# Feed-forward blocks: the low part of each activated chunk is computed on GpSimd instead of VectorE

## The chip, the cores and the metric

One Trainium2 chip, 8 cores. Each core runs the whole network on 2 of the 16 sequences (256 tokens of 256 numbers each), and no core talks to another. The metric is the device time of one execution in microseconds, that of the slowest core.

## What is computed

Four layers, each an attention block and a feed-forward block, each followed by a residual sum and a layer normalisation. The change touches the four feed-forward blocks alone. Cut to what matters they are:

```python
# hidden width 1024, 1024, 704, 688; x has 256 columns
side_a = x @ W_act          # in chunks of 128 hidden units
side_m = x @ W_mul
h      = act(side_a) * side_m      # silu, silu, sigmoid, silu
y      = h @ W_down
x      = layernorm(x + y)
```

The first block folds a Walsh-Hadamard transform into its weights, the second and third quantise their weights to three values, and the fourth takes its weights from a table of 16 entries by index.

## The kernel before

Every fp32 operand of a matrix product is kept as two numbers of the TensorE's rounded format: a high part (the rounded value) and a low part (what the rounding left over). So a product is done as high x high + high x low + low x high where the weights have two parts, and as weight x high + weight x low where the weights are exact (three values).

`ffn_block` (L582) runs four times; below the runs are called FFN 0, 1, 2 and 3. FFN 0 and 3 have weights in two parts (12 matmuls for a chunk's two sides, 6 for its down product), FFN 1 and 2 in one part (8 and 4). A block goes over 2 sequences b of M chunks m (M = 8, 8, 6, 6), and slot M*b + m is the unit of time in which its engines' programs are written. Numbered by slot, a chunk n passes through these steps:

- TensorE: `hidden_sides(n)` (L639) fills a PSUM bank, `down(n)` (L657) adds the chunk's down product. `down(n)` stands after `hidden_sides(n + 2)`, and it waits for the semaphore `h_lo`. The engine runs strictly in that order.
- ScalarE: `activate(n)` (L693) writes `acted`. Then, in the same slot, `h_to_hi(n - 1)` (L702) rounds the chunk before it.
- VectorE: `multiply(n)` (L735 or L737) writes `h32`, a ring of two, and so waits for `h_lo` of chunk n - 2. Then `h_to_lo(n - 1)` (L745) writes the low part, h32 minus the high part: 128x256 elements, both inputs and the output in SBUF.
- At slot m == 2 of the second sequence VectorE measures the first one (`measure`: L538 or L540, L545, L549), GpSimd computes the inverse root (`invert_root`, L558 and L561), and at m == 4 VectorE normalises (L568). At m == M - 1 VectorE writes the low part of the next sequence's transposed input (`xT_to_lo`, L725), which `hidden_sides` of that sequence waits for. At the end of a block measure, inverse root and normalisation of the second sequence follow one another.

Beside these steps each engine does, in every slot, a share of the preparation of later layers (`beside`), at the place in its order where `beside.<engine>` stands. `SplitWeights` copies high parts on ScalarE (L158) and subtracts low parts on VectorE (L163). `LookedUpWeights` looks table entries up, in 12 pieces c of 384 columns: GpSimd loads the indices (L448), compares them four times (L440) and stores the result (L465); ScalarE folds indices (L384) and writes leaves (L397); VectorE merges leaves (L419), seven merges for a piece. Its items are spread evenly over the slots, 17 of them over FFN 0, 15 over FFN 1, none over FFN 2 and 3. On GpSimd the first comparison of piece c waits until piece c - 2 is merged:

```python
        if k == 0:
            pool.wait_ge(self.loaded, 16 * (c + 1))
            if c >= 2:
                pool.wait_ge(self.merged, 7 * (c - 1))
```

VectorE does its merges two items later than the item that they belong to (`LAG = 2`). In FFN 0 the items fall so that GpSimd's first comparison of piece 9 stands in slot 4 and that of piece 10 in slot 11, while the merges that they wait for stand on VectorE in slots 5 and 12.

Of the kernel before, what the change touches and what calls it, by code (L numbers as in the profile page):

```python
# [32 lines left out]
SEQS = 16 // CORES  # L33
# [5 lines left out]
HI, LO = 0, 1  # L39
# [4 lines left out]
def wait(eng, sem, per, b, k):  # L44


    if per * b + k > 0:
        eng.wait_ge(sem, per * b + k)


def over_sequences(eng, body):

    for b in range(SEQS):
        body(b, b % 2, b == 0, b == SEQS - 1)
# [26 lines left out]
def f32(ap):  # L81

    return ap.bitcast(F32)
# [493 lines left out]
def of_chunk(scale, m):  # L577

    return scale[:, m:m + 1] if scale.shape[1] > 1 else scale[:]


def ffn_block(nc, name, x_all, consts, hidden, w, act_func, act_scale=None, mul_scale=None, down_scale=None, x_to=None, stored=None,  # L582
# [4 lines left out]
    parts, M = w["act"].shape[1], w["down"].shape[2]  # L587
# [3 lines left out]
    with ExitStack() as ctx:  # L591
# [3 lines left out]
        h32 = m_.sb("h32", [P, 2, TOK])  # L595
        h = m_.sb("h", [P, 2, M, TOK], F32R)
# [6 lines left out]
        h_hi, h_lo, down_done = m_.sem("h_hi"), m_.sem("h_lo"), m_.sem("down_done")  # L603
        block = ctx.enter_context(nc.Block())

        @block.sync
        def _(sp):
            for slot in range(SLOTS):
                beside.sync(sp, slot, SLOTS)
            if x_to is None:  # L610
                return
            for b in range(SEQS):
                norm.store(sp, b, x_to(b), stored)

            sp.wait_ge(stored, 16 * SEQS)
# [103 lines left out]
        @block.vector  # L719
        def _(dve):  # L720
            def xT_to_lo(b, par):


                dve.wait_ge(xT_hi, b + 1)
                dve.tensor_tensor(xT[:, par, LO], pT[:], f32(xT[:, par, HI]), ALU.subtract).then_inc(xT_lo, 1)  # L725

            def multiply(b, par, m):


                dve.wait_ge(acted_ready, M * b + m + 1)  # L730

                wait(dve, h_lo, M, b, m - 1)
                side = pH[(M * par + m) % BANKS][:, 1]
                if mul_scale is None:
                    step = dve.tensor_tensor(h32[:, m % 2], side, acted[:, m % 2], ALU.mult)  # L735
                else:
                    step = dve.scalar_tensor_tensor(out=h32[:, m % 2], in0=side, scalar=of_chunk(mul_scale, m),  # L737
                                                    in1=acted[:, m % 2], op0=ALU.mult, op1=ALU.mult)
                step.then_inc(h32_ready, 1)

            def h_to_lo(b, m):


                dve.wait_ge(h_hi, M * b + m + 1)
                dve.tensor_tensor(h[:, LO, m], h32[:, m % 2], f32(h[:, HI, m]), ALU.subtract).then_inc(h_lo, 1)  # L745

            def measure(b, par):


                dve.wait_ge(down_done, M * b + M)  # L750
                norm.add_and_measure(dve, b, par, pD[par][:], x_all[:, b], down_scale)

            def body(b, par, first, last):
                for m in range(M):
                    multiply(b, par, m)
                    if m >= 1:
                        h_to_lo(b, m - 1)
                    elif not first:
                        h_to_lo(b - 1, M - 1)
                    beside.vector(dve, M * b + m, SLOTS)  # L760
                    if m == 2 and not first:
                        measure(b - 1, 1 - par)
                    if m == 4 and not first:
                        norm.normalise(dve, b - 1, 1 - par)
                    if m == M - 1 and not last:
                        xT_to_lo(b + 1, 1 - par)

            xT_to_lo(0, 0)
            over_sequences(dve, body)
            h_to_lo(SEQS - 1, M - 1)  # L770
            measure(SEQS - 1, 1)
            norm.normalise(dve, SEQS - 1, 1)

        @block.gpsimd
        def _(pool):
            def body(b, par, first, last):
                for m in range(M):
                    beside.gpsimd(pool, M * b + m, SLOTS)
                    if m == 2 and not first:
                        norm.invert_root(pool, b - 1, 1 - par)  # L780

            over_sequences(pool, body)
            norm.invert_root(pool, SEQS - 1, 1)


# [1866 lines left out]
```

## Time and profile before

| | us |
|---|---|
| median of 3 runs | 697.5 (697.13 to 710.58) |
| the profiled execution, its own time | 696.81 |
| its span, slowest core (core 4) | 695.0 |
| spans of the 8 cores | 685.4 to 695.0 |
| busy in the span: PE / DVE / ACT / POOL | 534.9 / 424.3 / 298.2 / 153.7 |
| FFN 0, 1, 2, 3 in the span of core 4 (start to last instruction) | 208.6 to 257.3, 361.8 to 402.3, 495.0 to 526.1, 651.2 to 690.4 |

A timeline row gives start and length in us, engine (PE TensorE matmuls, PEld its weight loads, DVE VectorE, ACT ScalarE, POOL GpSimd), line, operation, what it writes and reads, the form and a count of merged instructions; in brackets how long the engine had been idle and what released it. Successive instructions of one engine overlap a little in such rows, so their lengths are slightly more than what each adds.

### The profile page before, as it was taken

What the parts mean: (1) busy time and instruction counts of PE and PEld (TensorE: products, weight loads), DVE (VectorE), ACT (ScalarE), POOL (GpSimd) and SP (SyncE); (2) the same over time, 40 slices, a digit from 0 to 9 for tenths busy, and PEclk for the clock granted to TensorE, in tenths of its full rate; (3) what the DMA queues carried; (4) which work ended last, traced back from release to release, by engine and by line L of the source; (5) the groups of instructions that cost most, each with busy time, mean ns of one, the idle gap of its engine ahead of it and who ended that gap; (6) DMA issues with size and microseconds to landing.
All of it is one profiled execution on the core that took longest, in us unless ns stands there. A gap on an engine that the chain in (4) does not pass through costs nothing. (4 is left out here: it accounts for less than half of the span.)

```text
span 695.0 us, 9778 instructions; the slowest of 8 cores (685.4 to 695.0 us)
## 1 busy us (share of the span) xinstructions
PE 534.9 (77%) x3578; PEld 440.2 (63%) x3578; DVE 424.3 (61%) x777; ACT 298.2 (43%) x533; POOL 153.7 (22%) x159
## 2 busy tenths in 40 slices
PE   3598898888449868798938779795586789988584
PEld 2598898887238757455528658684576455544584
DVE  2666798894754765634636849999365735452334
ACT  2447777663136734543627511000241545454231
POOL 0023453431332343101010039080003000000001
PEclk9689999999788988555968958998697656558798
DMA  7790122120002101111012010100001000000100
GB/s 170 208 267 14 54 96 83 67 69 1 0 0 71 39 28 45 44 45 46 12 21 74 12 46 8 51 12 22 21 19 46 1 22 24 1 1 1 46 1 32
DMA packets 13919, 31.59 MB, mean 45 GB/s; under 512 B 2736, under 2 KB 5936, under 8 KB 13488
## 3 DMA queue, kind: packets, MB, share of 16 engines
q1 hardware_dynamic: 12336, 26.25, 12.7%
q0 software_dynamic: 1536, 4.72, 2.1%
q8 instruction: 29, 0.48, 0.3%
q14 instruction: 18, 0.15, 0.1%
HBM read 28.08 MB, written 2.88 MB: 45 GB/s over the span
## 5 line engine op out<-in xcount | busy, mean ns | idle before, releaser
L440 POOL TENSOR_SCALAR all_lut_bit<-all_lut_buffers 128x384 uint8<-128x384 bf16 (+1 forms) x36 | 42.9, 1191 | 153.7 <-DVE all_lut_buffers L419 103.2
L397 ACT ACTIVATE all_lut_buffers<-all_lut_low_bit,all_lut,all_lut_steps 128x384 f32<-128x384 bf16 x96 | 66.5, 703 | 13.5 <-DVE all_lut_buffers L419 13.5
L639 PE MATMUL s_pH<-s_xT,all_of_ffn 128*128 128x256 f32 x368 | 57.4, 311 | 8.6 <-DVE s_xT L725 8.6
L558 POOL TENSOR_TENSOR s_rstd<-s_mean_var,all_eps 128x2 f32<-128x2 f32 x16 | 3.1, 194 | 275.1 <-DVE s_mean_var L549 275.1
L639 PEld LDWEIGHTS s_pH<-s_xT,all_of_ffn 128*128 128x128 f32 x368 | 53.1, 217 | 10.6 <-DVE s_xT L725 10.4
L1279 ACT ACTIVATE s_probs<-s_pST 128x1024 f32<-128x1024 f32 (+1 forms) x48 | 45.8, 954 | 31.0 <-PE s_pST L1175 15.7
L1356 DVE TENSOR_REDUCE s_q_pad<-s_pS 128x4 f32<-128x1024 f32 x32 | 38.7, 1224 | 32.5 <-PE s_pS L1156 32.4
L419 DVE COPY_PREDICATED all_lut_buffers<-all_lut_bit,all_lut_buffers 128x384 f32<-128x384 uint8 x84 | 52.7, 628 | 1.2
L2057 PE MATMUL s_pQ<-s_xT,a_q 128*128 128x256 f32 x192 | 33.6, 318 | 6.4 <-DVE s_qT L2249 6.1
L1196 PE MATMUL s_pV<-s_probs,s_v 128*32 128x256 f32 (+1 forms) x384 | 37.4, 530 | 1.4 <-ACT s_probs L1279 1.4
L1132 PE MATMUL s_pT<-all_ident,s_q_pad 128*128 128x128 f32 x116 | 29.1, 399 | 9.6 <-ACT s_kT L1271 7.5
L1175 PE MATMUL s_pST<-s_qT,s_kT 25*128 25x256 f32 (+1 forms) x192 | 30.4, 408 | 7.2 <-ACT s_probs L1279 7.1
L1156 PE MATMUL s_pS<-s_kT,s_qT 24*128 24x256 f32 (+1 forms) x192 | 33.4, 455 | 2.9 <-DVE s_q_pad L1356 2.7
L1271 ACT CAST s_qT<-s_pT 128x512 fp32r<-128x512 f32 x29 | 17.0, 587 | 43.3 <-PE s_pT L1132 43.3
L2124 PE MATMUL s_pV<-s_v,s_probs 128*128 128x130 f32 x256 | 34.0, 275 | 1.9 <-ACT s_probs L2205 1.2
L1156 PEld LDWEIGHTS s_pS<-s_kT,s_qT 24*128 24x128 f32 (+1 forms) x192 | 20.9, 277 | 21.8 <-issue 15.3
L1353 DVE TENSOR_REDUCE s_q_pad<-s_pS 128x2 f32<-128x256 f32 (+1 forms) x32 | 16.4, 553 | 29.7 <-PE s_pS L1138 29.7
L2057 PEld LDWEIGHTS s_pQ<-s_xT,a_q 128*128 128x128 f32 x192 | 28.5, 216 | 6.9 <-DVE s_qT L2249 6.3
L2124 PEld LDWEIGHTS s_pV<-s_v,s_probs 128*128 128x128 f32 x256 | 31.3, 190 | 2.2 <-ACT s_probs L2205 1.4
L1175 PEld LDWEIGHTS s_pST<-s_qT,s_kT 25*128 25x128 f32 (+1 forms) x192 | 21.9, 277 | 16.7 <-issue 9.5
L2151 PE MATMUL s_pOut<-a_out,s_oT 128*128 128x256 f32 x192 | 26.5, 287 | 6.6 <-DVE s_oT L2227 6.5
L1132 PEld LDWEIGHTS s_pT<-all_ident,s_q_pad 128*128 128x128 f32 x116 | 19.8, 203 | 16.3 <-ACT s_kT L1271 10.1
(235 smaller groups left out, 1266.3 us busy)
## 6 DMA issues: line engine op xcount, KB each, us to landing
a_split_raw<-in_a_q SPq DMA_DIRECT2D x4, 512.0 KB, 5.9
a_split_raw<-in_a_out SPq DMA_DIRECT2D x4, 512.0 KB, 4.9
all_shared<-in_f_act SPq DMA_DIRECT2D x1, 1024.0 KB, 8.3
all_shared<-in_f_mul SPq DMA_DIRECT2D x1, 1024.0 KB, 11.6
all_shared<-in_f_down SPq DMA_DIRECT2D x1, 1024.0 KB, 14.3
a_split_raw<-in_f_act SPq DMA_DIRECT2D x2, 512.0 KB, 8.6
a_split_raw<-in_f_mul SPq DMA_DIRECT2D x2, 512.0 KB, 7.3
a_split_raw<-in_f_down SPq DMA_DIRECT2D x2, 512.0 KB, 3.8
```

The lines of the kernel that those rows point to most:

```text
L397: self.nc.scalar.activation(self.leaf(c, v), self.low_bit[:, c % 2], ACT.Identity, scale=self.steps[:, v:v + 1], bias=self.lut[:, 2 * v:2 ...
L419: dve.copy_predicated(to, self.bit[:, c % 2, 3 - bit], of).then_inc(self.merged, 1)
L440: pool.tensor_scalar(to, of, self.THRESHOLDS[k], None, ALU.is_ge).then_inc(self.compared, 1)
L639: last = pe.matmul(bank[:, side], weights[:, wp, c, m * P:(m + 1) * P], xT[:, par, xp, c], start=side == 0 and c == 0 and (wp, xp) == prod ...
L1132: last = pe.transpose(bank[:, 2 * b + t], pad[:, s, t, (2 * i + b) * P:(2 * i + b + 1) * P], consts["ident"])
L1156: last = pe.matmul(pS[p % 2][:, j, at:at + end - start], qT[rows, s, b, t * P:(t + 1) * P], kT[rows, s, kb, start:end], start=t == 0, stop ...
L1175: last = pe.matmul(pST[:, j, at:at + end - start], kT[rows, s, kb, t * P:(t + 1) * P], qT[rows, s, b, start:end], start=t == 0, stop=not c ...
L1196: last = pe.matmul(bank[QUAD * g:QUAD * (g + 1), n % 2, start:end], v[:, s, t, kv], probs[:, (2 * n + g // 2) % PROB_PAIRS, g % 2, at:at + ...
L1279: nc.scalar.activation(probs[:, p % PROB_PAIRS], pST[:, :, 0:WIDTH], ACT.Exp, scale=scale).then_inc(probs_ready, 1)
L1356: dve.tensor_reduce(to, pS[p % 2][:].rearrange("p j (t q) -> p j t q", t=TILES), AX.X, ALU.max, negate=True).then_inc(max_ready, 1)
L2057: last = pe.matmul(out, weights[:, wp, c], xT[:, par, xp, c], start=c == 0 and wp == xp == HI, stop=c == DC - 1 and wp == LO)
L2124: last = pe.matmul(pV[:, t, 0:V_COLS], probs[:, h % WIDE_PROBS, kt, t * P:(t + 1) * P], v[:, par, kt], start=t == 0 and kt == 0, stop=kt = ...
```

## The change

`h_to_lo` moves from VectorE's program to GpSimd's. VectorE did it behind `multiply` and ahead of `beside.vector`; GpSimd does it ahead of `beside.gpsimd` of the same slot, and the last one behind its loop. Waits, operands and semaphores stay as they were.

```diff
@@ block.vector
-            def h_to_lo(b, m):
-                dve.wait_ge(h_hi, M * b + m + 1)
-                dve.tensor_tensor(h[:, LO, m], h32[:, m % 2], f32(h[:, HI, m]), ALU.subtract).then_inc(h_lo, 1)
             def body(b, par, first, last):
                 for m in range(M):
                     multiply(b, par, m)
-                    if m >= 1:
-                        h_to_lo(b, m - 1)
-                    elif not first:
-                        h_to_lo(b - 1, M - 1)
                     beside.vector(dve, M * b + m, SLOTS)
...
-            h_to_lo(SEQS - 1, M - 1)
             measure(SEQS - 1, 1)
@@ block.gpsimd
+            def h_to_lo(b, m):
+                pool.wait_ge(h_hi, M * b + m + 1)
+                pool.tensor_tensor(h[:, LO, m], h32[:, m % 2], f32(h[:, HI, m]), ALU.subtract).then_inc(h_lo, 1)
             def body(b, par, first, last):
                 for m in range(M):
+                    if m >= 1:
+                        h_to_lo(b, m - 1)
+                    elif not first:
+                        h_to_lo(b - 1, M - 1)
                     beside.gpsimd(pool, M * b + m, SLOTS)
                     if m == 2 and not first:
                         norm.invert_root(pool, b - 1, 1 - par)
             over_sequences(pool, body)
+            h_to_lo(SEQS - 1, M - 1)
             norm.invert_root(pool, SEQS - 1, 1)
```

## Rows read from the trace of the kernel before

**Rows 1.** The page's first part: busy time and share of each engine.
```profile
PE 534.9 (77%) x3578; PEld 440.2 (63%) x3578; DVE 424.3 (61%) x777; ACT 298.2 (43%) x533; POOL 153.7 (22%) x159
```

**Rows 2.** FFN 0 to 3: us, busy PE, PEld, DVE, ACT, POOL, clock, DMA, GB/s.
```profile
208.60:257.40 48.80, 39.72 (x298) 37.72 (x298) 30.86 (x77) 29.94 (x62) 15.48 (x18) 0.92 0.14 43
361.80:400.00 38.20, 29.39 (x200) 26.93 (x200) 26.92 (x61) 23.54 (x50) 3.52 (x5) 0.90 0.17 48
495.00:527.00 32.00, 22.75 (x152) 21.05 (x152) 16.66 (x44) 12.16 (x31) 1.92 (x4) 0.82 0.08 22
651.00:690.00 39.00, 31.45 (x224) 29.89 (x224) 16.47 (x42) 12.06 (x29) 1.92 (x4) 0.89 0.09 28
```

**Rows 3.** View of the moved line: durations, and who waited (us, times).
```profile
L745 DVE TENSOR_TENSOR s_h<-s_h x56: 406/415/687, 217.1 to 685.0; 128x256 fp32r<-128x256 f32 x56
...
  PE s_pD L657: 8.6, 11
```

**Rows 4.** GpSimd's two-input instructions of the same size: ns min/median/max.
```profile
L1844 POOL TENSOR_TENSOR s_rotated<-s_by_cos,s_by_sin x4: 724/727/731, 413.8 to 458.3; 128x256 f32<-128x256 f32 x4
L1835 POOL TENSOR_TENSOR all_x_all<-all_x_all,all_kept x4: 633/642/1348, 422.0 to 433.0; 128x256 f32<-128x256 f32 x4
```

**Rows 5.** Timeline of FFN 3: one chunk, and the end.
```profile
681.73 0.40 ACT L702 CAST s_h<-s_h 128x256 fp32r<-128x256 f32 x1
...
683.39 0.88 PE L657 MATMUL s_pD<-f_down,s_h 128*128 128x256 f32 x6
...
684.82 1.88 PE L657 MATMUL s_pD<-f_down,s_h 128*128 128x256 f32 x12 [0.55 <-DVE s_h L745]
```

**Rows 6.** Timeline of FFN 0 around slots 4 to 8.
```profile
226.65 1.88 DVE L419 COPY_PREDICATED all_lut_buffers<-all_lut_bit,all_lut_buffers 128x384 f32<-128x384 uint8 x3
...
226.79 0.97 PE L657 MATMUL s_pD<-f_down,s_h 128*128 128x256 f32 x6
...
228.71 3.65 POOL L440 TENSOR_SCALAR all_lut_bit<-all_lut_buffers 128x384 uint8<-128x384 int32 x3 [8.82 <-DVE all_lut_buffers L419]
228.81 0.69 DVE L745 TENSOR_TENSOR s_h<-s_h 128x256 fp32r<-128x256 f32 x1
...
231.94 0.97 PE L639 MATMUL s_pH<-s_xT,f_act 128*128 128x256 f32 x6 [1.43 <-DVE s_xT L725]
```

**Rows 7.** Timeline of FFN 0, slots 10 to 12, on the second sequence.
```profile
242.85 0.25 DVE L549 BATCH_NORM_AGGREGATE s_mean_var<-s_stats 128x2 f32<-128x6 f32 x2
...
243.85 0.97 PE L657 MATMUL s_pD<-f_down,s_h 128*128 128x256 f32 x6 [1.23 <-DVE s_h L745]
...
246.08 0.87 PE L657 MATMUL s_pD<-f_down,s_h 128*128 128x256 f32 x6
```

**Rows 8.** Timeline of FFN 2: chunk 1, chunk 8, and the end.
```profile
503.19 0.40 ACT L702 CAST s_h<-s_h 128x256 fp32r<-128x256 f32 x1
...
504.15 0.73 PE L657 MATMUL s_pD<-all_of_ffn,s_h 128*128 128x256 f32 x4
...
517.72 0.84 POOL L561 TENSOR_TENSOR s_rstd<-s_rstd,all_minus_half 128x2 f32<-128x2 f32 x1
...
518.07 0.74 PE L657 MATMUL s_pD<-all_of_ffn,s_h 128*128 128x256 f32 x4 [0.90 <-DVE s_h L745]
...
521.03 1.40 PE L657 MATMUL s_pD<-all_of_ffn,s_h 128*128 128x256 f32 x8 [0.79 <-DVE s_h L745]
```

**Rows 9.** Timeline of FFN 1, slot 11.
```profile
389.64 0.93 POOL L561 TENSOR_TENSOR s_rstd<-s_rstd,all_minus_half 128x2 f32<-128x2 f32 x1
390.03 0.74 PE L657 MATMUL s_pD<-all_of_ffn,s_h 128*128 128x256 f32 x4 [1.46 <-DVE s_h L745]
```

**Rows 10.** Core 5, FFN 0, in stretches of 4 us, columns as in rows 2.
```profile
228.00:232.00 4.00, 2.21 (x17) 1.80 (x16) 3.54 (x8) 2.23 (x5) 3.48 (x4) 1.00 0.19 66
232.00:236.00 4.00, 4.00 (x23) 4.00 (x23) 0.82 (x2) 1.88 (x4) 0.58 (x3) 0.57 0.13 53
236.00:240.00 4.00, 4.00 (x36) 4.00 (x36) 1.92 (x4) 1.91 (x4) 1.67 (x2) 1.00 0.18 49
```

## Prediction

> **What bounds the kernel now.** I read the busy shares first: TensorE is busy 77% of the span, VectorE 61%, GpSimd 22% [rows 1]. That suggests work should move from VectorE to GpSimd. Then I read the four feed-forward stages by themselves, since the change touches only these and each ends with all engines waiting for each other, so that what a stage gains or loses is carried whole to the end. TensorE is the busiest engine in all four; VectorE is close to it only in FFN 1 (26.9 of 38.2 us beside 29.4) [rows 2]. Next, who waits for the moved instruction: TensorE's down products, 8.6 us in 11 waits in the whole span [rows 3]. So VectorE's load matters only as far as this low part comes late for `down`. Last the timelines, to see what stands between a chunk's sides and its `down`, and what is queued on GpSimd where the subtraction is put.
>
> **What goes.** 56 subtractions of about 0.415 us leave VectorE [rows 3]. That gives time back only where VectorE's queue is last. The four turns of sequence are such places: `xT_to_lo` stood straight behind `multiply` and a subtraction, and TensorE waited 1.43 us for it in FFN 0 [rows 6]. Each turn is worth about 0.33 us, one subtraction started from start to start.
>
> **What comes: the price of one subtraction.** No 128x256 subtraction into the rounded format stands on GpSimd in this trace. The nearest rows are additions of the same size, all in SBUF: 0.72 to 0.73 us, and 0.63 to 1.35 at another line [rows 4]. I take 0.74, the isolated kind, and keep 0.63 and 1.35 as bounds. GpSimd also starts about 0.10 us after the instruction it waits for, VectorE 0.08. A low part is thus ready 0.40 + 0.10 + 0.74 = 1.24 us after its high part began; before it was 0.89. Each is 0.35 us later.
>
> **Where that is hidden.** In FFN 3 a high part begins at 681.73, so its low part would end at 682.97, and the down product begins at 683.39 [rows 5]: hidden, with 0.4 us to spare. FFN 0 has the same number of matmuls. In FFN 1 and 2, with 12 matmuls for a chunk instead of 18, nothing is spare: a high part begun at 503.19 now gives a low part at 504.43, and its down product starts at 504.15 [rows 8]. The first sequence collects 0.3 to 0.7 us, which the earlier `xT_to_lo` mostly gives back.
>
> **GpSimd's queue, FFN 0, slot 4.** Here lies the main cost. GpSimd's program in slot 4 is: low part of chunk 3, then the first comparison of piece 9, which waits for merges that VectorE does in slot 5. Today GpSimd stands idle there for 8.82 us and it harms nobody [rows 6]. With the change the low part of chunk 4 stands behind that comparison. VectorE's three merges end at 228.53 today (226.65 + 1.88), and at about 228.45 with one subtraction less ahead of them and a start 0.3 us later. The comparison runs from 228.63, about 1.2 us (three take 3.65), to 229.85; the low part takes until 230.6. `down(4)` starts at 230.65 instead of 226.79: +3.85 [rows 6]. `multiply(6)` waits for the same low part, `hidden_sides(7)` stands behind that `down`, and activation, product and `xT_to_lo` follow. Carried through, the second sequence begins at 235.35 instead of 231.94: +3.4, since an existing wait of 1.43 us absorbs the rest [rows 6].
>
> **Slots 10 and 11.** GpSimd's order is now: inverse root (waits for `measure`), then the low part of chunk 10. Before, VectorE needed 0.75 us from the end of the measurement (243.10) to release `down(10)` at 243.85 [rows 7]. Now it takes 1.15 for the two root instructions with their hand-over (the second alone 0.92 or 0.93 [rows 9]) + 0.74 + 0.1 for the next hand-over = 2.0 us: +1.2 more, in all +4.6. In slot 11 the first comparison of piece 10 waits for merges of slot 12, and those stand behind `multiply(12)`, which waits for the low part of chunk 10. In order: low part 10 at 248.4, `multiply(12)` 0.45, three merges 1.9, comparison 1.3, low part 11 at 252.85. `down(11)` starts at 252.9 instead of 246.08 [rows 7]: +6.8. The last four low parts come close together and follow one another on GpSimd at 0.74: +0.3. Sum for FFN 0: +7.1.
>
> **TensorE's clock.** In slot 4 TensorE now idles some 3.8 us in one piece. Core 5 shows what this may bring: there it was busy 2.21 of 4 us, and in the next 4 us the mean granted clock was 0.57 (nearly all of them at 1.2 instead of 2.4 GHz), with 23 matmuls where the following 4 us held 36 [rows 10]. That is 13/36 x 4 = 1.45 us. I add +1.5 once. Bounds: 0 (core 4 had the same wait of 1.43 us [rows 6] and kept its clock) and 4.5 (three such falls).
>
> **FFN 1.** The items here make GpSimd wait less: its two stores stand two slots and one slot behind their merges. What remains is the inverse root ahead of the low part of chunk 10. The root ends 390.57 - 0.33 = 390.25, the low part at 391.0, and `down(10)` goes from 390.03 to 391.0: +1.0 [rows 9]. Behind it VectorE's merges and ScalarE's copies are last, and they gain from the relief. Net +0.8.
>
> **FFN 2.** GpSimd has no comparisons, but the inverse root again: it ends at 518.45 (517.72 + 0.84, less the overlap), the low part of chunk 8 at 519.15, `down(8)` at 519.2 instead of 518.07: +1.1 [rows 8]. At the end three low parts queue: the last ends at 523.2, its `down` at 523.25 instead of 521.5 (521.03 + four matmuls): +1.75 for the stage.
>
> **FFN 3.** The turn gives 0.33, the inverse root takes 0.4 (chunk 8, `down` otherwise hidden), the end 0.4: two low parts of 0.74 in a row instead of 0.42 ahead of a `down` that today starts at 684.82 [rows 5]. Rounded with what the turn leaves: +0.4.
>
> **Sum.** 7.1 + 1.5 + 0.8 + 1.75 + 0.4 = 11.55. The profiled execution took 696.81 us by its own time (span 695.0, 1.8 around it), 0.7 under the median shown; 696.81 + 11.55 = 708.4 us, 1.7% slower. A measurement of this kernel tells a change of about 2% from none, so this is within.
>
> **A shared port.** Where a low part on VectorE ran beside a GpSimd comparison it took 0.69 us instead of 0.41 [rows 6], and one of GpSimd's four additions took 1.35 instead of 0.64 [rows 4]. The Trainium skill, SBUF — State Buffer, "Who interferes with whom", says that a VectorE instruction with two SBUF inputs and a GpSimd instruction that reads SBUF exclude each other, and that the later one waits for the whole of the first. The two rows agree with it in direction; the merges and L163 would be such instructions. What it would make of the time is the first rival.
>
> **Rivals.**
> 1. The two engines block each other. 32 low parts of FFN 0 and 1 stand beside merges or weight splits on VectorE; if each pays 0.7 (1.35 - 0.64) and a third of them is last, +7.5: 716. For: the two rows. Against: in the long holds VectorE is finished before GpSimd goes on. With it goes the case of repeated falls of the clock, 4.5 instead of 1.5: 711 to 720. Chance 0.22.
> 2. The holds in slots 4 and 11 are absorbed, because VectorE reaches its merges earlier without subtractions, so that only the root and the ends cost: 696.8 + 1.2 (FFN 0) + 0.8 + 1.75 + 0.4 = 701. Against: the merges stand behind `multiply` of their slot, which waits for ScalarE, and a comparison of 1.2 us and the 0.74 come behind them in any case. Chance 0.13.
> 3. The other side: VectorE's relief decides. The point is whether TensorE's 8.6 us of waits for low parts [rows 3] vanish since GpSimd is free sooner than VectorE. If half of them and the four turns (1.3) went, 696.8 - 5.6 = 691. It needs low parts that wait for VectorE's queue more than 0.35 us each and no hold on GpSimd. Chance 0.06.
>
> **How the numbers follow.** The forecast has 0.59, with a range of its own of 703 to 713 (subtraction 0.63 to 0.9 on some ten subtractions that are last, clock 0 to 3). 8 in 10 over all cases reach from 700, into rival 2, to 717, into rival 1. Slower by over 2% (above 711.5): rival 1 nearly whole, and 0.07 of the forecast's case, 0.27. Faster by over 2% (below 683.5): 0.01. Within: 0.72.
>
> **What would show it.** The low part on GpSimd at 0.70 to 0.78 us; in FFN 0 a wait of TensorE of more than 3 us for L745's successor in slot 4, and another of about 2 us in slot 11, each released by GpSimd, and GpSimd waiting there for L419; FFN 0 8 to 9 us longer, FFN 3 under 1. It is wrong if FFN 0 grows by under 4 us, or if low parts take over 1 us at the median, or if stages without feed-forward change.

## The result, and the profile after

| | before | after |
|---|---|---|
| median of 4 runs, us | 704.04 (697.13 to 723.29) | 723.12 (719.64 to 725.6) |
| ratio, 95% interval | | 1.037 (1.0244 to 1.0496) |
| profiled execution, us | 696.81 | 725.15 |
| its span on the slowest core | 695.0 (core 4) | 723.3 (core 6) |

The medians are over all runs; the ratio and the comparisons below leave out executions in which the cores of one die were slowed (of after, those of 719.64 and 725.6 us). The change makes the kernel 3.7% slower. 708.4 us with a range of 700 to 717 was forecast, and "within 2%" was held likeliest: both wrong.

The busy shares first, which answer to [rows 1]:

```profile
PE 556.1 (77%) x3578; PEld 456.8 (63%) x3578; DVE 413.0 (57%) x721; ACT 298.3 (41%) x533; POOL 193.9 (27%) x215
```

56 instructions went from DVE to POOL. POOL grew by 40.2 us, but DVE lost only 11.3, where 56 x 0.415 = 23.2 us of subtractions left it. And PE's same 3578 matmuls are busy 21.2 us longer. Neither fact is in the sum of the forecast.

The view of the moved line, with those who waited for it (us, times), which answers to [rows 3]:

```profile
L769 POOL TENSOR_TENSOR s_h<-s_h x56: 716/733/911, 217.2 to 713.6; 128x256 fp32r<-128x256 f32 x56
...
  PEld s_pD L657: 25.4, 25
  PE s_pD L657: 18.9, 18
  DVE s_h L737: 6.7, 4
  DVE s_h L735: 2.3, 2
```

The price of one subtraction is the forecast one (0.74 us; median 0.733); the longest on this core took 0.91. TensorE waits 18.9 us for low parts instead of 8.6.

Where the time goes stage by stage on the slowest core: the windows of the four feed-forward stages, columns as in [rows 2].

```profile
208.70:269.20 60.50, 43.58 (x298) 41.62 (x298) 27.53 (x61) 29.94 (x62) 27.47 (x34) 0.84 0.11 35
372.10:414.00 41.90, 32.88 (x200) 30.06 (x200) 24.56 (x44) 23.35 (x50) 14.90 (x21) 0.83 0.14 43
510.40:542.40 32.00, 24.12 (x152) 21.56 (x152) 12.69 (x28) 12.15 (x31) 9.53 (x14) 0.82 0.08 22
680.10:719.10 39.00, 31.13 (x224) 29.37 (x224) 13.10 (x30) 12.06 (x29) 10.57 (x16) 0.89 0.08 28
```

Each holds the stage's whole set of matmuls, as the windows of before do. From here on the length of a stage is taken from its first matmul to the first matmul of the next stage. In these lengths, core 4 of before beside core 6 of after, split into what PE is busy (the rows above and [rows 2]) and the rest, in which it is not:

| stage | before | after | difference | PE busy longer | PE idle longer | forecast (idle part) |
|---|---|---|---|---|---|---|
| FFN 0 | 49.9 | 61.7 | +11.8 | +3.9 | +7.9 | +7.1 |
| FFN 1 | 41.8 | 45.7 | +3.9 | +3.5 | +0.4 | +0.8 |
| FFN 2 | 32.3 | 36.0 | +3.7 | +1.4 | +2.3 | +1.75 |
| FFN 3 | 43.8 | 43.2 | -0.6 | -0.3 | -0.3 | +0.4 |
| sum | | | +18.8 | +8.5 | +10.3 | +10.05 |
| last attention stage | 123.8 | 133.7 | +9.9 | | | 0 |
| other stages | | | -0.4 | | | 0 |

The sum of the stalls came as forecast, 10.3 us for 10.05, though FFN 1 and 3 have less of them and FFN 0 and 2 more. What was put at 1.5 us, TensorE working at half its clock, shows as 8.5 us of longer matmuls in the feed-forward stages, and a stage that the change doesn't touch is 9.9 us longer on this core. The same split as a mean over all 8 cores of both kernels gives 10.2 us longer idle and 7.1 us longer busy for the four stages together, and a last attention stage 2.6 us longer. That the clock is what makes TensorE busy longer can be added up: its busy time inside the stretches at 1.2 GHz, halved, grew by 8.3 us between these two cores.

The timeline of FFN 0 around slot 4, which answers to [rows 6], and the two `down` of slots 10 and 11, which answer to [rows 7]:

```profile
226.82 1.83 DVE L419 COPY_PREDICATED all_lut_buffers<-all_lut_bit,all_lut_buffers 128x384 f32<-128x384 uint8 x3
...
228.82 1.16 POOL L440 TENSOR_SCALAR all_lut_bit<-all_lut_buffers 128x384 uint8<-128x384 int32 x1 [4.32 <-DVE all_lut_buffers L419]
...
230.07 0.72 POOL L769 TENSOR_TENSOR s_h<-s_h 128x256 fp32r<-128x256 f32 x1
230.84 1.65 PE L657 MATMUL s_pD<-f_down,s_h 128*128 128x256 f32 x6 [3.74 <-POOL s_h L769]
...
232.29 1.48 PE L639 MATMUL s_pH<-s_xT,f_act 128*128 128x256 f32 x6
...
251.21 0.98 PE L657 MATMUL s_pD<-f_down,s_h 128*128 128x256 f32 x6 [2.15 <-POOL s_h L769]
...
255.71 0.97 PE L657 MATMUL s_pD<-f_down,s_h 128*128 128x256 f32 x6 [2.12 <-POOL s_h L769]
```

Merge, comparison, low part, `down(4)`: the chain of the prediction, which had `down(4)` at 230.65; it is at 230.84. The six matmuls from there on take 1.65 and 1.48 us where such a group took 0.97. The windows of this core around the two holds show why:

```profile
228.00:232.00 4.00, 1.16 (x5) 1.16 (x6) 1.70 (x4) 1.57 (x3) 3.01 (x3) 0.71 0.00 0
232.00:236.00 4.00, 4.00 (x21) 4.00 (x19) 0.40 (x1) 0.91 (x3) 0.84 (x3) 0.50 0.20 66
256.00:260.00 4.00, 4.00 (x25) 4.00 (x25) 1.84 (x4) 1.40 (x4) 3.77 (x5) 0.63 0.00 0
```

After the wait the granted clock is 0.50 (1.2 instead of 2.4 GHz) and 21 matmuls get done where 36 did at full clock [rows 10]: (36 - 21)/36 x 4 = 1.7 us. After the wait of slot 11 it falls a second time: (36 - 25)/36 x 4 = 1.2 us. The prediction counted one fall. In FFN 1 this core's clock fell twice more where before it did not: behind a wait of 1.88 us for `xT_to_lo` (matmuls from 391.99) and behind one of 2.63 us for the low part that stands behind the inverse root:

```profile
403.57 1.06 PE L657 MATMUL s_pD<-all_of_ffn,s_h 128*128 128x256 f32 x4 [2.63 <-POOL s_h L769]
```

That this costs stage length shows within the one execution. In FFN 1 three cores took 43.7 to 43.9 us with TensorE busy 30.2 to 30.6, and the five others 45.7 or 45.8 with 32.3 to 32.9.

In FFN 1 VectorE's merges and weight splits (L163) run beside the new GpSimd instruction:

```profile
380.96 0.74 POOL L769 TENSOR_TENSOR s_h<-s_h 128x256 fp32r<-128x256 f32 x1 [0.93 <-ACT s_h L702]
381.02 1.13 DVE L419 COPY_PREDICATED all_lut_buffers<-all_lut_bit,all_lut_buffers 128x384 f32<-128x384 uint8 x1
...
384.76 0.73 POOL L769 TENSOR_TENSOR s_h<-s_h 128x256 fp32r<-128x256 f32 x1 [1.36 <-ACT s_h L702]
384.83 2.89 DVE L419 COPY_PREDICATED all_lut_buffers<-all_lut_bit,all_lut_buffers 128x384 f32<-128x384 uint8 x3
```

Three merges take 2.89 us, beside this subtraction and the next one (at 386.52); alone they took 1.88 [rows 6]. One takes 1.13, and the shortest of all 84 takes 0.53. GpSimd's instruction keeps its 0.73 or 0.74 where it began first. Where it began 0.2 us into a merge, it was the one to take longer: over the 8 cores ten of the 448 took 0.91 to 0.97 us, all ten so placed. In FFN 2 a 128x128 split runs beside it:

```profile
530.99 0.73 POOL L769 TENSOR_TENSOR s_h<-s_h 128x256 fp32r<-128x256 f32 x1 [1.32 <-ACT s_h L702]
531.14 0.73 DVE L163 TENSOR_TENSOR all_of_attention<-f_a_split_raw,all_of_attention 128x128 fp32r<-128x128 f32 x1
```

Such a split took 0.29 us before. Here it ends at 531.87, 0.15 us behind GpSimd's end; the single merge above ends 0.45 behind. So VectorE's instruction ends about its own duration behind GpSimd's end. The Trainium skill, SBUF — State Buffer, "Who interferes with whom", calls the shared port pair "an exclusive lock"; the trace agrees but for 0.08 us (the merge) and 0.14 us (the split), by which each ends sooner than after a full wait. Summed over FFN 1: VectorE was busy 26.92 us [rows 2]; less 16 subtractions of 0.416 that is 20.3, and it is 24.56. 4.3 of the 6.7 us of relief are gone, by this account to blocking.

### The profile page after: what moved, and what is told of

It reads as the page before. It is cut to its first block and busy times, and to the rows that moved or that the text cites. A ratio compares the mean times of both kernels' runs of the same rounds, so it can differ in the third digit from the quotient of the medians.

```text
span 723.3 us, 9778 instructions; the slowest of 8 cores (699.1 to 723.3 us)
## 1 busy us (share of the span) xinstructions
PE 556.1 (77%) x3578; PEld 456.8 (63%) x3578; DVE 413.0 (57%) x721; ACT 298.3 (41%) x533; POOL 193.9 (27%) x215
## 5 line engine op out<-in xcount | busy, mean ns | idle before, releaser
L769 POOL TENSOR_TENSOR s_h<-s_h 128x256 fp32r<-128x256 f32 x56 | 41.1, 738 | 85.9 <-ACT s_h L702 85.4
L639 PEld LDWEIGHTS s_pH<-s_xT,all_of_ffn 128*128 128x128 f32 x368 | 54.1, 220 | 10.4 <-DVE s_xT L725 10.1
L1279 ACT ACTIVATE s_probs<-s_pST 128x1024 f32<-128x1024 f32 (+1 forms) x48 | 45.8, 954 | 34.3 <-PE s_pST L1175 19.9
L419 DVE COPY_PREDICATED all_lut_buffers<-all_lut_bit,all_lut_buffers 128x384 f32<-128x384 uint8 x84 | 56.2, 669 | 1.2
L1196 PE MATMUL s_pV<-s_probs,s_v 128*32 128x256 f32 (+1 forms) x384 | 40.4, 566 | 1.0 <-ACT s_probs L1279 0.9
L657 PE MATMUL s_pD<-f_down,s_h 128*128 128x256 f32 (+1 forms) x168 | 27.2, 303 | 12.1 <-POOL s_h L769 10.7
L657 PEld LDWEIGHTS s_pD<-f_down,s_h 128*128 128x128 f32 (+1 forms) x168 | 23.5, 204 | 14.1 <-POOL s_h L769 12.5
```

The costliest lines, as they stand in the source:

```text
L419: dve.copy_predicated(to, self.bit[:, c % 2, 3 - bit], of).then_inc(self.merged, 1)
L639: last = pe.matmul(bank[:, side], weights[:, wp, c, m * P:(m + 1) * P], xT[:, par, xp, c], start=side == 0 and c == 0 and (wp, xp) == prod ...
L657: last = pe.matmul(pD[par][:, t], h[rows, hp, m, t * P:(t + 1) * P], w["down"][rows, wp, m], start=m == 0 and t == 0 and (wp, hp) == produ ...
L769: pool.tensor_tensor(h[:, LO, m], h32[:, m % 2], f32(h[:, HI, m]), ALU.subtract).then_inc(h_lo, 1)
L1196: last = pe.matmul(bank[QUAD * g:QUAD * (g + 1), n % 2, start:end], v[:, s, t, kv], probs[:, (2 * n + g // 2) % PROB_PAIRS, g % 2, at:at + ...
L1279: nc.scalar.activation(probs[:, p % PROB_PAIRS], pST[:, :, 0:WIDTH], ACT.Exp, scale=scale).then_inc(probs_ready, 1)
```

## The experiments

Stage lengths as defined above, mean over the 8 cores (over cores 4 to 7 where marked), and the span of the profiled execution as a mean over the cores and on the slowest:

| kernel | FFN 0 | FFN 1 | FFN 2 | FFN 3 | mean core | slowest |
|---|---|---|---|---|---|---|
| before | 49.5 | 41.8 | 32.4 | 43.7 | 691.1 | 695.0 |
| before, again | 49.3 | 42.0 | 32.4 | 43.5 | 690.1 | 696.8 |
| after | 60.7 | 45.0 | 35.5 | 43.6 | 709.7 | 723.3 |
| FFN 0 only | 61.1 | 41.9 | 32.8 | 43.2 | 703.1 | 708.3 |
| all but FFN 2 | 60.9 | 44.5 | 32.3 | 43.6 | 706.1 | 713.5 |
| FFN 2 only | 49.9 | 41.8 | 35.0 | 42.7 | 692.6 | 698.1 |
| filler matmuls | 59.8 | 44.3 | 36.0 | 43.6 | 703.7 | 714.6 |
| comparisons late (2, 3, 5, 7) | 58.9 | 44.9 | 36.4 | 43.5 | 706.0 | 720.9 |
| comparisons late (2, 3, 4, 5) | 55.4 | 45.7 | 35.7 | 43.5 | 706.6 | 713.6 |
| the same, root behind low part | 52.9 | 42.7 | 35.1 | 42.8 | 696.1 | 705.2 |
| the same kernel, timed run | 52.3 | 42.3 | 35.1 | 42.4 | 691.2 | 700.5 |
| spare subtraction beside before | 53.2 | 48.0 | 36.2 | 43.3 | 706.2 | 710.9 |
| spare write beside before (stages: 4 to 7) | 51.9 | 42.4 | 32.5 | 43.2 | 698.0 | 707.6 |

Each row is one profiled execution, so a difference of a few us in the whole time says little; the stages, which repeat from core to core, carry the argument.

**One stage at a time.** The moved subtraction is done on GpSimd in the named stages (s1, s3, s5 and s7 are FFN 0 to 3) and on VectorE, at its old place, in the others.

```diff
+    on_pool = name in ("s1",)
...
-                    if m >= 1:
+                    if on_pool and m >= 1:
                         h_to_lo(b, m - 1)
```

FFN 0 only:

> GpSimd does the low parts in FFN 0 alone; FFN 1, 2 and 3 are as before. Stage lengths by core, from the first matmul of a stage to the first of the next, were FFN 0 49.5 us before and 60.7 after (means of 8 cores), FFN 1 41.9 and 44.9, FFN 2 32.4 and 35.5, FFN 3 43.7 and 43.6; the last attention stage 124.0 before on every core, and 124.3, 128.9 or 133.7 after. Theory (places in GpSimd's queue, each stage for itself): FFN 0 60 to 62, FFN 1 41.9, FFN 2 32.4, and the last attention stage 124 on all 8 cores; slowest span 702 to 710. Rival (the late stages lose because FFN 0 shifts everything against the clock): FFN 1 or the last attention stage longer here too, on some cores.

Measured: 710.22 us beside 700.56 of before on the same chip; FFN 0 61.1, the others as before. So FFN 0 holds +11.6 of the loss by itself, and its loss carries over undiminished: the mean core is at 703.1 beside 691.8. Yet two cores had a last attention stage of 127.1 and 127.2 us, where 124 on all was expected, with FFN 1 to 3 unchanged.

All but FFN 2:

> GpSimd does the low parts in FFN 0, 1 and 3; in FFN 2 VectorE does them. Theory: the long variants of the last attention stage (128.9 and 133.7 us on three cores) come from a fall of the clock inside FFN 2, some 9 us ahead of that stage instead of 4, which the wait for the low part behind the inverse root brings about. Then FFN 2 is 32.4 and the last attention stage 123.8 to 124.5 on all 8 cores; slowest span 708 to 713 instead of 723. Rival (its length has nothing to do with FFN 2, only with when it starts): again one or more cores above 127.

Measured: 715.33 us; FFN 0, 1 and 3 as in after, FFN 2 as before. The stages don't lean on each other. The last attention stage was 124 us on six cores and 125.9 on two, with no 129 or 134. The second execution of before has a core at 125.9 too.

FFN 2 only:

> The subtraction on GpSimd in FFN 2 alone, on VectorE in FFN 0, 1 and 3. FFN 2 should take 35.0 to 36.2 us as with the whole change (32.4 before), and FFN 0 and 1 be as before (49.5, 41.8). Theory A (the long last attention stages of the changed kernel, 129 to 134 us on three cores where 124 is usual, are a consequence of FFN 2 alone): two to four cores show 127 us or more here too, and the slowest core is at 703 to 710. Theory B (they depend on when each core's clock falls, with everything ahead of them): none or one, slowest core 697 to 702.

Measured: 699.96 us beside 697.63 (median of 13 runs of before on the same chip). FFN 2 +2.6 as with the whole change, and no core with a long last attention stage: three had a short one, 117.5 us. So FFN 2's stalls alone don't bring the long ones, and without them there was none of 129 or 134 either; what the traces add to this stands under "The long last attention stages" below.

**Filler matmuls.** In FFN 0 TensorE does 24 and 14 spare matmuls ahead of the two late `down`, so that it doesn't idle; the waits stay.

```diff
             def down(b, par, m):
+                if name == "s1" and (b, m) in ((0, 4), (1, 3)):
+                    if b > 0:
+                        pe.wait_ge(norm.z_ready, b)
+                    for i in range(24 if b == 0 else 14):
+                        pe.matmul(pD[1 - par][:, 0], w["act"][:, HI, 0, 0:P], xT[:, par, HI, 0],
+                                  start=True, stop=True, skip_group_check=True)
```

> The changed kernel, with 24 matmuls that nothing reads in front of the wait for the low part of chunk 4 and 14 in front of that of chunk 11, both in FFN 0, in time in which TensorE waits for GpSimd anyway. Theory (the holds cost twice, once as a wait and once as a fall of the granted clock behind it): TensorE stays at full clock in FFN 0 behind both holds, and FFN 0 shrinks from 60.7 to 56 to 58 us although the work grows. Rival (the clock behind the holds costs nothing, since GpSimd and ScalarE are last there): FFN 0 60 us or more.

Measured: FFN 0 59.8 instead of 60.7, with the clock at 1.2 GHz for 8 to 12 us of it instead of 11 to 20. The expected 56 to 58 was missed, and by 0.2 us so was the rival's 60. The timeline of core 6 shows why: `down(4)` now runs at full clock, but TensorE then waits 1.98 us for `xT_to_lo` (matmuls from 232.09), and the clock falls there instead. TensorE's own matmuls, without the spare ones, were busy some 41.0 us instead of 42.7. So 1.7 us less of slow matmuls made the stage 0.9 us shorter. So the 8.5 us of the first table are not a saving that a steady clock would give back in full; a likely reason, not shown, is that TensorE would have waited for a part of that time anyway. FFN 1 and 2, where nothing was filled, are within 0.7 us of after.

**The holds in GpSimd's queue.** The comparisons of a piece are moved to later items, so that the first one no longer stands ahead of its merges by two slots.

```diff
-            if c < len(self.chunks) and v in (0, 1, 3, 5):
-                self.compare(pool, c, (0, 1, 3, 5).index(v))
+            if c < len(self.chunks) and v in (2, 3, 5, 7):
+                self.compare(pool, c, (2, 3, 5, 7).index(v))
```

> The changed kernel; GpSimd's four comparisons of a piece stand at items 2, 3, 5 and 7 of it instead of 0, 1, 3 and 5, so that the first one stands behind the merges it waits for and no longer in front of a low part that has to pass. Theory (the two holds are the main cost of FFN 0): TensorE waits there under 0.6 us for chunks 4 and 11 instead of 3.7 and 2.1, its clock stays high, and FFN 0 is 51 to 54 us; FFN 2 stays 35.5. Rival (the slower subtraction and the shared access of GpSimd and VectorE to memory cost it, chunk by chunk): FFN 0 stays above 57.

Measured: FFN 0 58.9, where the theory had 51 to 54 and the rival over 57; TensorE still waited up to 2.5 us for a low part. This edit moves also the later comparisons, and ScalarE now waited 1.69 us for one of them (core 0, at 226.02); so it doesn't tell the hold's price. With the items 2, 3, 4, 5 only the first two move far:

> The changed kernel; the first comparison of a piece stands at item 2 of it instead of 0, the second at 3 instead of 1, the third at 4 instead of 3, the fourth stays at 5. The run before this one moved the fourth to 7 and so made ScalarE wait for it (1.7 us, L397 behind L440) in place of TensorE, so its 58.9 us for FFN 0 did not separate the two. Theory A (the holds in slots 4 and 11): no wait of TensorE over 1 us for the low parts of chunks 4 and 11, no fall of the clock behind them, FFN 0 53 to 56 us from 60.7. Theory B (neighbourhood and slower subtraction): FFN 0 above 58.

Measured: FFN 0 55.4 instead of 60.7. The timeline of core 6, the fastest in this stage (52.2 us), where the comparison used to hold:

```profile
223.59 0.73 POOL L769 TENSOR_TENSOR s_h<-s_h 128x256 fp32r<-128x256 f32 x1 [2.11 <-ACT s_h L702]
223.65 2.77 DVE L419 COPY_PREDICATED all_lut_buffers<-all_lut_bit,all_lut_buffers 128x384 f32<-128x384 uint8 x3
...
224.37 0.98 PE L657 MATMUL s_pD<-f_down,s_h 128*128 128x256 f32 x6 [0.29 <-POOL s_h L769]
...
224.96 1.00 POOL L769 TENSOR_TENSOR s_h<-s_h 128x256 fp32r<-128x256 f32 x1 [0.64 <-ACT s_h L702]
...
226.59 1.16 POOL L440 TENSOR_SCALAR all_lut_bit<-all_lut_buffers 128x384 uint8<-128x384 int32 x1 [0.63 <-DVE all_lut_buffers L419]
226.59 0.87 PE L657 MATMUL s_pD<-f_down,s_h 128*128 128x256 f32 x6
```

The first row is the low part of chunk 4. `down(4)`, at 224.37, waits 0.29 us for it instead of 3.74, and the comparison, now behind the low part of chunk 5, waits 0.63 us instead of 4.32; `down(5)`, at 226.59, waits for nothing. The second sequence begins 23.2 us after the stage's first matmul, as a mean over the cores (after: 28.1, before: 22.7). So the two holds were worth 5.3 us with the clock that goes with them. The blocking is still there: 2.77 us for three merges, and 1.00 for the subtraction that began inside one of them.

**The inverse root behind the next low part.** On top of the last edit:

```diff
                 for m in range(M):
...
+                    if m == 3 and not first:
+                        norm.invert_root(pool, b - 1, 1 - par)
                     beside.gpsimd(pool, M * b + m, SLOTS)
-                    if m == 2 and not first:
-                        norm.invert_root(pool, b - 1, 1 - par)
```

> As the run with the first comparison late, and GpSimd's inverse root of the first sequence stands behind the next low part, in slot 3 of the second sequence, instead of ahead of it. Theory: the wait for the low part behind the root goes, 1 to 2 us in each of FFN 0, 1 and 2: FFN 2 33.0 to 34.0 us from 35.5, FFN 1 42.5 to 44 from 44.9, FFN 0 1 to 2 less than without this edit. Rival (the wait is VectorE's measurement, not the order on GpSimd): under 0.5 us less in each.

Measured: FFN 0 52.9, FFN 1 42.7, FFN 2 35.1; the mean core 696.1, 5 us over before. FFN 1, with no hold left, loses 0.9 us instead of 3.2; since the comparisons alone had left it at 45.7, that is the root's doing, 3.0 us. In FFN 2 it gave only 0.6 us, and the expected 33.0 to 34.0 was missed. The same kernel again, timed in more runs:

> The changed kernel with GpSimd's first comparison moved from the second item of a piece to the third, behind the third one's step (order 2, 3, 4, 5), and the inverse root put behind the low part of slot 3: the same kernel that took 707.05 us in one execution beside 697.2 of before. Theory A (holds in GpSimd's queue made about 10 us, the neighbourhood of the two engines the rest): 703 to 709, 1.008 to 1.016 of before, so slower than before but by less than 2%. Rival (with the holds gone, VectorE's relief shows): 0.99 to 1.00.

Measured: 706.4 us beside 697.63, ratio 1.0101 (1.0063 to 1.0139). That is where theory A put it; relief alone doesn't show. So even with both holds gone the kernel with low parts on GpSimd is 1% slower than with them on VectorE. Little of that is in the typical core: over the executions behind this ratio the mean core is 2.0 us over before (693.5 beside 691.5, 8 and 13 executions) and the slowest core 6.5 (702.7 beside 696.2). In its profiled execution the four stages are 4.8 us longer than before, and the last attention stage 3.7 us shorter at the mean, with two cores at 128.4 and 128.9 us that make the slowest. TensorE's waits for low parts in its profiled execution:

```profile
L769 POOL TENSOR_TENSOR s_h<-s_h x56: 717/737/1016, 216.5 to 690.8; 128x256 fp32r<-128x256 f32 x56
...
  PEld s_pD L657: 16.1, 24
  PE s_pD L657: 10.0, 18
```

10.0 us, about as before (8.6). This was the best version that the experiments pointed to, and it beats the change, not before.

**Only the neighbourhood.** VectorE keeps the low parts. GpSimd, where the change puts its subtraction, does a spare one of the same size on buffers of its own, which nobody waits for.

```diff
+            def h_to_spare(b, m):
+                pool.wait_ge(h_hi, M * b + m + 1)
+                pool.wait_ge(spare_done, M * b + m + 1)
+                pool.tensor_tensor(spare[:, 2], spare[:, 0], spare[:, 1], ALU.subtract).then_inc(spare_done, 1)
```

> The kernel before, whose low parts VectorE goes on computing, and beside them GpSimd does a subtraction of the same size on three spare tiles, at the place in its order where the changed kernel puts the low part, and nobody waits for it. It adds work that the result doesn't use. It shows the price of the neighbourhood alone: GpSimd busy in memory beside VectorE's merges and splits, with no late low part. Theory A (the two engines shut each other out, and that is the missing part of FFN 0 and 1): L419 takes 0.8 us or more at the mean instead of 0.63, FFN 0 grows by 1.5 to 3 us from 49.5, FFN 1 by 1 or more from 41.9, FFN 2 stays within 0.5 of 32.4. Theory B (only lateness costs): all four stages within 0.5 us of before.

Measured: 713.13 us beside 697.17; FFN 0 +3.7, FFN 1 +6.2, FFN 2 +3.8, where FFN 2 was expected to stay within 0.5. An instruction whose result nobody uses costs 16 us, 14.9 on the mean core. To tell a blocked read from a busy queue, the control writes a constant of the same duration instead:

```diff
-                pool.tensor_tensor(spare[:, 2], spare[:, 0], spare[:, 1], ALU.subtract).then_inc(spare_done, 1)
+                pool.memset(spare[:], 1.0).then_inc(spare_done, 1)
```

> The kernel before with the low parts on VectorE, and on GpSimd in each slot, at the place where the change puts the subtraction, a constant written into 128x768 spare elements (0.74 us, as long as the subtraction, but it reads nothing from SBUF). In the run with a spare subtraction at this place FFN 0, 1, 2 took 53.2, 48.0 and 36.1 us where 49.5, 41.8 and 32.4 stood before, and in FFN 1 VectorE's 16 low parts took 754 ns at the mean instead of 416. Theory A (VectorE's second SBUF input and GpSimd's reads exclude each other): a write alone harms nothing, VectorE's low parts stay at 416 to 430 ns at the mean, FFN 1 at 41.5 to 42.7 and FFN 2 at 32.0 to 33.0; in FFN 0 what GpSimd's comparisons lose by 0.74 us a slot may remain, under 1.5. Theory B (it is GpSimd's later comparisons and roots that cost, or any access of GpSimd to SBUF): FFN 1 stays over 45 and FFN 2 over 34.5.

Measured, on cores 4 to 7: FFN 0 51.9, FFN 1 42.4, FFN 2 32.5; over all 8 cores it is 51.8, 42.8 and 32.8. (The whole run took 709.85 us, but its slowest cores, 0 and 2, had mean clocks of 0.770 and 0.762 over the whole span, cores 4 to 7 had 0.795 to 0.829; so only the stages are compared.) VectorE's costliest groups in FFN 1 (busy, mean ns), core 4, 355 to 412 us, with the spare subtraction:

```profile
L746 DVE TENSOR_TENSOR s_h<-s_h 128x256 fp32r<-128x256 f32 x16 | 12.0, 754 | 0.0
L419 DVE COPY_PREDICATED all_lut_buffers<-all_lut_bit,all_lut_buffers 128x384 f32<-128x384 uint8 x13 | 9.4, 721 | 0.2
L738 DVE SCALAR_TENSOR_TENSOR s_h<-s_pH,all_scales,s_acted 128x256 f32<-128x256 f32 x16 | 7.6, 477 | 7.4 <-ACT s_acted L694 6.9
```

and with the write:

```profile
L419 DVE COPY_PREDICATED all_lut_buffers<-all_lut_bit,all_lut_buffers 128x384 f32<-128x384 uint8 x13 | 7.7, 595 | 0.2
L738 DVE SCALAR_TENSOR_TENSOR s_h<-s_pH,all_scales,s_acted 128x256 f32<-128x256 f32 x16 | 7.6, 477 | 8.2 <-ACT s_acted L694 7.9
L746 DVE TENSOR_TENSOR s_h<-s_h 128x256 fp32r<-128x256 f32 x16 | 6.6, 415 | 0.2 <-ACT s_h L703 0.2
```

and GpSimd's line over the whole of that run:

```profile
L780 POOL MEMSET s_spare<- 128x768 f32 x56 | 41.4, 739 | 65.7 <-ACT s_h L703 64.5
```

GpSimd is as long busy (739 ns each) at the same places, and VectorE's instructions are as in the kernel before: 415 ns, 595 ns. With the subtraction, which reads two operands from SBUF, VectorE's low parts take 754 ns and its merges 721, while `multiply`, which has one input in PSUM and one in SBUF, keeps its 477. So it is GpSimd's reading that blocks VectorE's instructions with two SBUF inputs, not GpSimd's being busy. The Trainium skill, SBUF — State Buffer, "Who interferes with whom", makes the same distinction: contention with a GpSimd instruction that reads SBUF, "not with one that only writes it". Of the 3.7, 6.2 and 3.8 us, the write leaves 2.4, 0.6 and 0.1: in FFN 1 and 2 nearly all comes of the blocking, with the clock that follows from it (in FFN 1 on core 4 PE was busy 32.5 us for the same 200 matmuls with the subtraction, 29.5 with the write). In FFN 0 most of it is left by the write too, more than the 1.5 us expected; I take it for what GpSimd's comparisons lose by 0.74 us a slot, which no run separates. These are prices in a kernel whose VectorE keeps its subtractions, and they are blocked as well. They show that the blocking is real and costs stage length; its share in the changed kernel, where they are gone, no run measures by itself.

**The long last attention stages.** The mean core went from 691.5 us (before, 13 runs on the chip of the timed kernel) to 710.1 (after, the two runs behind the ratio), +18.6, and the slowest core from 696.2 to 721.2, +25. So some 6 us come only from the slowest being further from the mean. Windows over the last attention stage alone, of four cores: after, core 6 and core 4; the timed kernel, core 2 and core 0.

```profile
546.40:680.10 133.70, 114.58 (x704) 74.25 (x705) 60.03 (x94) 57.59 (x77) 7.34 (x11) 0.53 0.04 13
```

```profile
537.90:662.30 124.40, 104.10 (x704) 67.22 (x705) 60.01 (x94) 57.49 (x77) 7.36 (x11) 0.62 0.04 14
```

```profile
528.40:657.30 128.90, 109.67 (x704) 71.36 (x705) 60.04 (x94) 57.42 (x77) 7.35 (x11) 0.57 0.04 13
```

```profile
531.00:648.50 117.50, 94.91 (x704) 61.64 (x705) 60.02 (x94) 56.71 (x77) 7.38 (x11) 0.70 0.05 14
```

Same 704 matmuls, same VectorE time to 0.03 us; only the granted clock differs, 0.53 to 0.70, and the stage follows it over 16 us. In after core 6 had come out of FFN 2 at a low clock (0.54 over its last 10.4 us), core 4 at 0.82:

```profile
536.00:546.40 10.40, 4.35 (x22) 3.55 (x21) 4.07 (x11) 1.08 (x3) 2.35 (x6) 0.54 0.00 0
```

```profile
527.50:537.90 10.40, 3.60 (x24) 3.03 (x25) 4.63 (x12) 1.08 (x3) 3.33 (x7) 0.82 0.00 0
```

This holds beyond the pair. Four kernels have the change's FFN 2 with GpSimd's order as it is (after, filler, and the first two with late comparisons), 32 cores in all. Of these the 8 that had a granted clock of 0.54 or 0.55 over the last 10.4 us of FFN 2 took 128.9 or 133.7 us for the attention stage, every one of them, and the 24 others 117.4 to 127.3. With the root moved (16 cores) the stage goes with the clock there too, on other values: 117.4 or 117.5 us on nine cores at 0.67 or 0.68, 124.4 on two at 0.82, 128.4 to 133.7 on five at 0.69 to 0.72. So the stage's length goes with the state in which a core leaves FFN 2, and in the two executions of before no core was below 0.79 there. One value doesn't give one length in every kernel (0.67 went with 124.6 in FFN 2 only), and no run forces it; that the one causes the other, and what sends cores of one execution to different states, is left open. The runs show that it goes both ways, and that the slowest of 8 picks the worst. In the profiled execution of before all eight were at 123.8 to 124.5; in a second profiled one of the same kernel six were at 124, one at 119.2 and one at 125.9.

## Why the prediction was wrong, step by step

- **Price of a subtraction.** 0.74 forecast, 0.733 at the median. Right.
- **Slot 4.** `down(4)` at 230.65 forecast, 230.84 measured; the second sequence at 235.35 + 1.5 for the clock = 236.85, measured 237.74. Right in mechanism and close in time, and shown by moving the comparison.
- **Slots 10 and 11.** `down(10)` waits 2.15 us and `down(11)` 2.12, each for L769, as forecast. They start at 251.21 and 255.71, forecast at 248.45 and 252.9 plus 1.5 for the clock, so some 1.3 us late. TensorE's idle time in FFN 0 grew by 7.9 for 7.1.
- **TensorE's clock: the step that failed.** "I add +1.5 once." It fell behind both holds in FFN 0 on the slowest core, and TensorE was busy 3.9 us longer there; in FFN 1, where the forecast counted no fall and there were two, 3.5; in FFN 2 1.4. With -0.3 in FFN 3 that is 8.5 us where 1.5 stood (7.1 on the mean core). The bound of 4.5 (three falls) was too low too: it was drawn from FFN 0 alone. How much of these 8.5 us reached the end is known in part: 0.9 us for 1.7 with the filler matmuls in FFN 0, 2.0 us of stage for 2.3 of busy time between the two groups of cores in FFN 1.
- **FFN 1, "they gain from the relief. Net +0.8".** +3.2 at the mean. The wait behind the root came about as forecast (2.63 us instead of 1.46, for +1.0), but the gain behind it did not show: 4.3 of the 6.7 us of relief went, and on the slowest core the clock is nearly the whole of the loss: idle +0.4, busy +3.5. Moving the root took 3.0 away.
- **FFN 2.** +1.75 forecast, +3.1 measured (+3.7 on the slowest core, idle +2.3 of it): low parts in a row at the end as forecast, and their `down` at the half clock (2.37 us for 8 matmuls where 1.40 stood [rows 8]).
- **FFN 3.** +0.4 forecast, -0.2 measured (43.54 us beside 43.72): the low part is hidden. On the two slowest cores the turn comes 0.7 us earlier (18.8 us into the stage instead of 19.5), twice what was forecast, and the last `down` ends at 35.5 in both.
- **"Each ends with all engines waiting for each other, so that what a stage gains or loses is carried whole to the end."** For the mean core that nearly held: +17.3 in the four stages, +18.6 in the span. For the slowest it didn't: the forecast put nothing for the stages without feed-forward, and the last attention stage took 9.9 us more on the slowest core (2.6 at the mean). This is the second step that failed, and the prediction named it as a sign of being wrong. Of the 16.8 us by which the profiled execution exceeds the forecast (725.15 beside 708.4), 7.0 are the clock's term and 9.9 this one.
- **Rival 1** (the engines block each other, repeated falls, 0.22) named what was missing, but looked for the price in the wrong place: it let the low parts on GpSimd pay 0.7 each, yet these kept 0.73 at the median and VectorE's merges and splits paid. With its 711 to 720 it fell short too. **Rival 2** (holds absorbed) is out by TensorE's waits of 3.74 and 2.12 us in slots 4 and 11. **Rival 3** (relief) is out too: with the holds removed by hand the kernel is still 1% slower.

## What to carry to other kernels

A subtraction moved to GpSimd gives VectorE back less than its own duration where it reads SBUF beside VectorE instructions with two SBUF inputs (here 2.4 of 6.7 us in FFN 1): subtract the blocked time from the relief before counting it. And an in-order queue that waited harmlessly becomes a hold for everything put behind it; look first at what the instruction ahead waits for. Where a stall stands in front of TensorE, count its return at half clock in every stage that gets one, not once. And where the slowest of 8 cores counts, look at the stages behind the change on every core: the worst of them sets the time.

## What was not expected of the hardware

- Who pays for a conflict depends on who starts: GpSimd's subtraction kept 0.73 us where it started first, and VectorE's merge went from 0.53 to 1.13, its 128x128 split from 0.29 to 0.73; where the merge was under way, GpSimd's took 0.91 to 1.00. A write of GpSimd of the same length harmed neither (415 and 595 ns, as before).
- One and the same stage of 704 matmuls took 117.5, 124.4, 128.9 or 133.7 us at granted clocks of 0.70, 0.62, 0.57 and 0.53, and which of them a core gets can differ within one execution.
